# Graph attention on one core: scores, softmax and aggregation as one program with one ring of gathered rows

### What is the reference?

```python
for l in range(L):
    q = (x @ Wq[l] + bq[l]).reshape(N, H, D)
    k = (x @ Wk[l] + bk[l]).reshape(N, H, D)
    v = (x @ Wv[l] + bv[l]).reshape(N, H, D)
    a = (q[dst] * k[src]).sum(-1) * scale
    amax = jax.ops.segment_max(a, dst, num_segments=N)
    e = jnp.exp(a - amax[dst])
    denom = jax.ops.segment_sum(e, dst, num_segments=N)
    alpha = e / (denom[dst] + 1e-16)
    agg = jax.ops.segment_sum(alpha[:, :, None] * v[src], dst, num_segments=N).reshape(N, C)
    x = agg + (x @ Ws[l] + bs[l]) + enc
```

### Which lines change?

The three programs become one, `edge_attention`, without a barrier inside and without loops. GpSimd issues 664 gathers in one sequence, 332 k rows and then 332 v rows, into one ring of 28 buffers; a v gather waits only until its buffer's former row was multiplied or weighted. The one-hot matrix that the query matmuls take is no longer turned on TensorE: the indexing stage writes the slots' local destinations to DRAM as rows (`local_rows`), SyncE loads eight slots of them at a time to all partitions, and VectorE compares four slots at once with the partition's number. The products have 8 buffers in place of 16, the sums go into the scores directly, and the weights overwrite the scores. The q parts, the softmax's arrays, the base rows and the weighted rows share one space, the products, one-hots and the aggregate another; the PSUM tiles of the softmax are those of the scores. The softmax's own steps (left out below) are as before.

```diff
+USED = ET + NT - 1
...
+    T["local_rows"] = nc.dram_tensor("local_rows", (SLOTS, P), BF16).ap()
...
+                sp.wait_ge(kept_rows, len(blocks))
+                for b, n in blocks:
+                    sp.dma_start(T["local_rows"][b * P:b * P + n, :], local_rows[0:n, b, :]).then_inc(rows_out, 16)
+                sp.wait_ge(rows_out, 16 * len(blocks))
...
+                vec.wait_ge(flat, 1)
+                for b, n in blocks:
+                    vec.tensor_copy(local_rows[0:n, b, :], psl[0:n, b, :]).then_inc(kept_rows, 1)
...
+                pe.wait_ge(localised, 1)
+                for b, n in blocks:
+                    last = pe.transpose(psl[0:n, b, :], T["local"][:, b * P:b * P + n], T["ident"][:])
+                last.then_inc(flat, 1)
...
-def score_edges(nc, a, T, layer, k_dram, scores):
+def edge_attention(nc, a, T, layer, k_dram, v_dram, base_dram, q_space, y_space, scores):
...
+        B, V, R, NB = 4, 2, 8, 28
+        BATCHES = USED // B
+        PER_ROWS = 8
+        ring = m.sb("ring", [P, NB, C])
+        hot = m.sb("hot", [P, R, P])
...
+        prod = y_space[:, 0:2 * B * C].rearrange("p (i c) -> p i c", c=C)
+        cut = 2 * B * C
+        row_bytes = PER_ROWS * P // 2
+        rows_at = [y_space[:, cut + k * row_bytes:cut + (k + 1) * row_bytes].bitcast(BF16) for k in range(2)]
+        cut += 2 * row_bytes
+        hotT = [y_space[:, cut + k * B * P // 2:cut + (k + 1) * B * P // 2].bitcast(BF16) for k in range(2)]
...
+        agg = y_space[:, 0:NT * AW].rearrange("p (t w) -> p t w", w=AW)
...
+        x = q_space[:, 0:NT * C].rearrange("p (t c) -> p t c", c=C)
+        wv = q_space[:, 4 * RUN:4 * RUN + R * AW].rearrange("p (r w) -> p r w", w=AW)
+        psQ = [m.ps(f"psQ{i}", [P, C]) for i in range(B)]
+        psA = m.ps("psA", [P, 2, 2, C])
+        pst = [psQ[i][:].rearrange("p (k e) -> p k e", e=P) for i in range(2)]
...
+            @block.sync
+            def _(sp):
+                for k in range(-(-USED // PER_ROWS)):
+                    n = min(PER_ROWS, USED - k * PER_ROWS)
+                    if k >= 2:
+                        sp.wait_ge(hotT_ready, (k - 1) * (PER_ROWS // B))
+                    sp.dma_start(rows_at[k % 2][:, 0:n * P].rearrange("p (u e) -> p u e", u=n),
+                                 T["local_rows"][k * PER_ROWS:k * PER_ROWS + n, :].partition_broadcast(P)
+                                 ).then_inc(rows_in[k % 2], 16)
+                sp.wait_ge(stored, len(parts))
+                for t in range(NT):
+                    if t:
+                        sp.wait_ge(weighted, t * U)
+                    sp.dma_start(x[:, t, :], base_dram[t * P:(t + 1) * P, :]).then_inc(base_in, 16)
+                sp.wait_ge(base_in, 16 * NT)
+            @block.gpsimd
+            def _(pool):
+                for n in range(2 * USED):
+                    if n >= NB:
+                        if n - NB < USED:
+                            pool.wait_ge(multiplied, n - NB + 1)
+                        else:
+                            pool.wait_ge(weighted, n - NB - USED + 1)
+                        pool.sem_inc(started, 1)
+                    s = n % USED
+                    pool.indirect_dma_start(ring[:, n % NB, :], None, k_dram if n < USED else v_dram,
+                                            bass.IndirectOffsetOnAxis(ap=T["src"][:, s:s + 1], axis=0)
+                                            ).then_inc(landed[n % NB], 16)
+            @block.vector
+            def _(vec):
+                vec.memset(zeros[:], 0.0).then_inc(blank, 1)
+                vec.memset(scores[:, USED * H:], 0.0).then_inc(padded, 1)
+                def one_hots(j):
+                    k, at = divmod(j * B, PER_ROWS)
+                    if at == 0:
+                        vec.wait_ge(rows_in[k % 2], k // 2 * 16 + 16)
+                    if j >= 2:
+                        vec.wait_ge(queried, j * B - B)
+                    vec.tensor_scalar(hotT[j % 2], rows_at[k % 2][:, at * P:at * P + B * P], T["part"][:, 0:1], None,
+                                      ALU.is_equal).then_inc(hotT_ready, 1)
+                one_hots(0)
+                for j in range(BATCHES):
+                    if j < BATCHES - 1:
+                        one_hots(j + 1)
+                    if j >= 2:
+                        vec.wait_ge(reduced_act, (j - 1) * (B - V) * H)
+                    for i in range(B):
+                        s = j * B + i
+                        vec.wait_ge(landed[s % NB], s // NB * 16 + 16)
+                        vec.wait_ge(queried, s + 1)
+                        vec.tensor_tensor(prod[:, s % (2 * B), :], psQ[i][:], ring[:, s % NB, :],
+                                          ALU.mult).then_inc(multiplied, 1)
+                    vec.wait_ge(multiplied, j * B + V)
+                    at = j * B % (2 * B)
+                    vec.tensor_reduce(scores[:, j * B * H:(j * B + V) * H],
+                                      prod[:, at:at + V, :].rearrange("p i (h d) -> p i h d", h=H), AX.X,
+                                      ALU.add).then_inc(reduced, 1)
...
+                for s in range(USED):
+                    n = USED + s
+                    if s % 8 == 0:
+                        if s >= 16:
+                            vec.wait_ge(weighted, s - 8)
+                        end = min(s + 8, USED)
+                        vec.tensor_scalar(wt[:, s // 8 % 2, 0:end - s, :], weights[:, s:end, :], 1.0, None, ALU.mult
+                                          ).then_inc(staged, 1)
+                    if s >= R:
+                        vec.wait_ge(summed, s - R + 2)
+                    vec.tensor_scalar(hot[:, s % R, :], lane, local[:, s:s + 1], None, ALU.is_equal).then_inc(hots, 1)
+                    if s % B == 0:
+                        if s >= R:
+                            vec.wait_ge(summed, s + B + 1 - R)
+                        vec.tensor_scalar(wv[:, s % R:s % R + B, C:AW], weights[:, s:s + B, :], 1.0, None, ALU.mult
+                                          ).then_inc(beside, 1)
+                    if s % 8 == 0:
+                        vec.wait_ge(staged, s // 8 + 1)
+                    vec.wait_ge(landed[n % NB], n // NB * 16 + 16)
+                    vec.tensor_tensor(wv[:, s % R, 0:C].rearrange("p (h d) -> p h d", h=H),
+                                      ring[:, n % NB, :].rearrange("p (h d) -> p h d", h=H),
+                                      wt[:, s // 8 % 2, s % 8, :].unsqueeze(2).to_broadcast([P, H, D]),
+                                      ALU.mult).then_inc(weighted, 1)
+            @block.scalar
+            def _(act):
+                for j in range(BATCHES):
+                    for i in range(V, B):
+                        s = j * B + i
+                        act.wait_ge(multiplied, s + 1)
+                        for head in range(H):
+                            at = prod[:, s % (2 * B), head * D:(head + 1) * D]
+                            act.activation(at, at, ACT.Copy, accum_out=scores[:, s * H + head:s * H + head + 1]
+                                           ).then_inc(reduced_act, 1)
+                act.wait_ge(reduced_act, BATCHES * (B - V) * H)
+                act.wait_ge(reduced, BATCHES)
+                act.wait_ge(padded, 1)
...
+                for j in range(BATCHES):
+                    tiles = node_tiles(nc, pe, T, j * B, B)
+                    pe.wait_ge(hotT_ready, j + 1)
+                    for i in range(B):
+                        if j:
+                            pe.wait_ge(multiplied, j * B + i - B + 1)
+                        for k in range(3):
+                            last = pe.matmul(psQ[i][:], hotT[j % 2][:, i * P:(i + 1) * P],
+                                             one(qp[:, k, bass.ds(tiles[i], 1), :]), start=(k == 0), stop=(k == 2))
+                        last.then_inc(queried, 1)
+                pe.wait_ge(multiplied, USED)
...
+                for s in range(USED):
+                    if s % B == 0:
+                        tiles = node_tiles(nc, pe, T, s, B)
+                    d = tiles[s % B]
+                    pe.wait_ge(hots, s + 1)
+                    pe.wait_ge(beside, s // B + 1)
+                    pe.wait_ge(weighted, s + 1)
+                    pe.wait_ge(evicted, d + 1)
+                    for e, (lo, hi) in enumerate(halves):
+                        last = pe.matmul(psA[:, bass.ds(d % 2, 1), e, 0:hi - lo].rearrange("p o w -> p (o w)"),
+                                         hot[:, s % R, :], wv[:, s % R, lo:hi], start=False, stop=True,
+                                         skip_group_check=True)
+                    last.then_inc(summed, 1)
+        return agg, x
...
             for layer in range(LAYERS):
                 with ExitStack() as stack:
                     m = Memory(nc, stack, f"layer{layer}")
+                    q_space = m.sb("q_space", [P, 3 * NT * C // 2])
```

(231 more changed lines are left out.)

21 lines of the change are left out of this document (9 added, 12 removed).

### Where does the old version spend its time?

The page is one execution under the profiler, slowest core; times in us unless marked ns, Lnnn a source line. Parts: engine busy times, 40 slices in busy tenths (PEclk is TensorE's granted clock), DMA queues, the critical chain, the costliest instruction groups (busy, mean ns, idle before and its releaser), DMA issues. The chain is left out here.

```text
span 3562.9 us, 54565 instructions
## 1 busy us (share of the span) xinstructions
PE 2599.8 (73%) x11106; PEld 1799.4 (51%) x11107; DVE 2447.2 (69%) x4728; ACT 1286.6 (36%) x6512; POOL 1731.3 (49%) x1645
## 2 busy tenths in 40 slices
PE   1899767647777669966766677770778896289998
PEld 1687323225555548822322455550665664267776
DVE  6555888887777755588888777778343545855555
ACT  0101888860000010078887000002333321554444
POOL 0012777746777601177775577774002532444444
PEclk8899898979999979989998799995898998689999
DMA  3433777746777653367776477772204322211010
GB/s 114 166 115 111 209 210 210 209 125 199 224 221 224 182 188 115 108 193 209 209 209 170 148 224 221 223 219 68 94 0 130 106 94 81 98 36 36 35 42 28
DMA packets 195462, 517.07 MB, mean 145 GB/s; under 512 B 29816, under 2 KB 30690, under 8 KB 195374
## 3 DMA queue, kind: packets, MB, share of 16 engines
q0 software_dynamic: 107520, 352.41, 34.1%
q1 hardware_dynamic: 76334, 142.71, 11.5%
q10 hardware_dynamic: 11520, 20.98, 1.6%
HBM read 453.19 MB, written 62.79 MB: 145 GB/s over the span
## 5 line engine op out<-in xcount | busy, mean ns | idle before, releaser
L1121 PE MATMUL agg_psA<-agg_wv,agg_hot 128*128 128x264 f32 (+1 forms) x2688 | 656.8, 395 | 190.2 <-DVE agg_hot L1071 139.7
L761 POOL DMA_INDIRECT agg_vbuf<-v_rows,edges_src x672 | 637.1, 948 | 297.8 <-issue 178.0
L761 POOL DMA_INDIRECT score_kbuf<-k_rows,edges_src x672 | 637.8, 949 | 257.4 <-issue 164.7
L865 PE MATMUL score_psQ<-layer_q_parts,score_hotT 128*128 x2016 | 533.8, 421 | 190.5 <-DVE score_prod L829 138.6
L1121 PEld LDWEIGHTS agg_psA<-agg_wv,agg_hot 128*128 128x128 f32 x2688 | 488.4, 190 | 359.1 <-issue 296.9
L885 ACT ACTIVATE score_prod<-score_prod 128x64 f32<-128x64 f32 x2688 | 644.0, 242 | 52.7 <-DVE score_prod L829 52.0
L1081 DVE TENSOR_TENSOR agg_wv<-agg_vbuf,agg_wt 128x512 f32<-128x512 f32 x672 | 460.8, 686 | 169.0 <-DMA agg_vbuf<-v_rows,edges_src 158.2
L885 ACT ACTIVATION_READ_ACCUMULATOR score_prod<-score_prod 128x1 f32 x2688 | 505.2, 188 | 0.0
L829 DVE TENSOR_TENSOR score_prod<-score_psQ,score_kbuf 128x512 f32<-128x512 f32 x672 | 439.8, 687 | 91.7 <-DMA score_kbuf<-k_rows,edges_src 70.8
L102 PE MATMUL proj_psP<-proj_w,proj_xT 128*128 128x512 f32 x1920 | 454.1, 396 | 17.6 <-DVE proj_xT L703 9.1
L865 PEld LDWEIGHTS score_psQ<-layer_q_parts,score_hotT 128*128 128x128 bf16 x2016 | 211.9, 105 | 453.1 <-issue 305.2
(11 more groups left out here) (274 smaller groups left out, 3206.9 us busy)
## 6 DMA issues: line engine op xcount, KB each, us to landing
score_kbuf<-k_rows,edges_src POOLq DMA_INDIRECT x672, 3.6
agg_vbuf<-v_rows,edges_src POOLq DMA_INDIRECT x672, 3.7
proj_enc<-xn_rows SPq DMA_DIRECT2D x40, 256.0 KB
base_rows<-proj_enc SPq DMA_DIRECT2D x40, 256.0 KB, 2.0
k_rows<-proj_out ACTq DMA_DIRECT2D x40, 256.0 KB, 2.6
v_rows<-proj_out ACTq DMA_DIRECT2D x40, 256.0 KB, 2.1
layer_x<-base_rows SPq DMA_DIRECT2D x40, 256.0 KB
xn_rows<-index_x SPq DMA_DIRECT2D x5, 1024.0 KB, 4.3
```

The lines of the kernel that those rows point to most:

```text
L761: pool.indirect_dma_start(bufs[:, s % U, :], None, table, bass.IndirectOffsetOnAxis(ap=T["src"][:, s:s + 1], axis=0)).then_inc(landed[s % ...
L865: last = pe.matmul(psQ[i][:], hotT[:, j % 2, i, :], one(qp[:, k, bass.ds(d, 1), :]), start=(k == 0), stop=(k == 2))
L1121: last = pe.matmul(psA[:, bass.ds(d % 2, 1), e, 0:hi - lo].rearrange("p o w -> p (o w)"), hot[:, u, :], wv[:, u % R, lo:hi], start=False, ...
```

### How long did it take before?

| | |
|---|---|
| median of 3 runs | 3563.61 us (3562.41 to 3564.74) |
| the profiled execution | 3564.63 us, span 3562.9 us, granted clock 0.906 |
| busy | PE 2599.8 us (73%), PEld 1799.4, DVE 2447.2 (69%), ACT 1286.6 (36%), POOL 1731.3 (49%) |
| k gathers (L761) | 672, busy 637.8 us, 949 ns each, 3.6 us to landing |
| v gathers (L761) | 672, busy 637.1 us, 948 ns each, 3.7 us to landing |

### What happened to the run time?

The kernel now needs 2.4% less time.

3477.18 us median (3474.07 to 3478.2), against 3564.5 us of the kernel before in the same runs: a ratio of 0.9755, 95% interval 0.9744 to 0.9765. 87 us less were measured, 91 were forecast.

A forecast was written before the change was run, and what follows sets the result against it. GpSimd's row gathers, their number and its standstill between stages, were taken to bound both edge stages. Savings of 47 us a layer, 94 us for two, less about 3 us for indexing, gave 3473 us, between 3455 and 3500.

The forecast's parts named there:

- The pace: Both edge stages: GpSimd's row gathers bind at 1.254 us each, while VectorE's multiply takes 687 ns a row and idles.
- Eight gathers fewer a layer: Score and aggregation passes: four padding slots go from each, 2 x 4 x 1.254 = 10.0 us a layer.
- 28 v gathers during the softmax: Between the stages: 28 v gathers run in the 47.3 us GpSimd stood still, 35.1 us a layer.
- some 10 us of idling before a full ring: After the 28 v gathers: GpSimd idles some 10 us until the first weighted row frees a buffer.
- The barriers: Softmax's last weight copies to first weighted row: two block ends with barriers go, about 2 us.
- The indexing stage: Indexing stage: writing the new rows of local indices costs about 3 us, once.
- The danger: Score stage: fewer product buffers and straight-line programs make consumers lag, 1.45 us a row, about 3600 us; slower given 0.04.

### Why was the prediction right, and which of its terms were not?

**Main cause: GpSimd's row gathers set the end of each layer, and the change lets them run through the softmax and removes eight of them.** With the v gathers held until the softmax was done, the kernel took 3534.5 us, with the empty slots put back 3501.8 us, and with both 3562.4 us, against 3477.2 us for the change and 3565.4 us for the kernel before: these two things are all of the gain that can be measured. In the changed kernel GpSimd no longer stands still at all: 663 steps of 1.251 us (as the 331 steps between k gathers took 414.0 us) and 13.4 us for four lengthened gathers make 842.8 us from the first k to the last v gather of a layer, and 842.5 and 842.4 were measured, against 887.2 and 887.9 before.

- *The pace (gathers bind, at 1.254 us each; the consumers are faster): right.* Before and after, a gather followed the last by 1.25 us: after the change 281 gathers took 350 us in the scores and 256 took 320 us in the aggregation, 1.25 us each. Beside them VectorE still waits for landed rows, 70.2 us of 350 in the scores.
- *Eight gathers fewer a layer, 10.0 us: right.* Put back, they lengthened the time from the first k to the last v gather by 10.9 and 11.0 us in the two layers.
- *28 v gathers during the softmax, worth 35 us a layer, and then some 10 us of idling before a full ring: mis-sized, and its picture was wrong.* 25 had started by the time the first row was weighted, and there was no idling. In place of the idle time stands a loss that the sum didn't have: while VectorE ran the softmax's two scans (5.76 us each) and two scalar_tensor_tensor operations (3.02 us each), four gathers took 5.45 + 5.48 + 3.48 + 2.75 = 17.2 us in place of 3.8, 13.4 us a layer. The early start was worth 29.7 us a layer, by the run that held it back.
- *Why the total came out all the same.* The loss fell into the time that GpSimd would have idled. An estimate from the rows of the kernel after: with no gather lengthened, the 28th v gather ends at 795.2 us and the 29th starts at about 805.4, 0.8 us after the first row is weighted (the lag in the run named next), so GpSimd idles the 10 us of the forecast. The 29th started at 808.99. So the lengthened gathers cost some 3.6 us a layer and not 13.4. A run points the same way: with most of one input of the scans in PSUM, the gathers beside that part took 0.95 us again, GpSimd waited 5.44 us for the first weighted row, and a layer's gathers were done 2.5 us sooner, though the scans had cost their two gathers 9.0 us. 47 us a layer were forecast and 45 measured. The mechanism of the gain was foreseen; that the loss left out of the sum and the idle time put into it largely cancelled is luck.
- *The barriers, 2 us from the last copies of the weights to the first weighted row: too low for that stretch, about right for GpSimd, and hardly to be seen in the end.* From the end of the last copy to the start of the first weighting it was 4.8 us before (808.4 to 813.1) and 0.5 us after (803.4 to 803.9); 2.4 us of the 4.8 were VectorE's wait for the first v row, which after the change had long landed. With the v gathers held and the empty slots back, GpSimd went from the last k gather to the first v gather in 45.6 and 45.5 us in the two layers, where it took 47.3 and 48.1 before. That kernel's time is 0.9994 of before, with an interval that holds 1.
- *The indexing stage, 3 us more: mis-sized, 0.3 to 0.8.* The load of the projection behind it started at 92.93 us before, at 93.27 after the change, and at 93.46 to 93.77 in the four other kernels with the same indexing code. The first k gather came 2.9 us later than before, but in these five kernels it came at 342.5 to 345.2 us, so the projection in between moves by that much from one to the next.
- *The danger (consumers that fall behind the gathers, at 1.45 us a row, 3600 us) did not come.* The products have half as many buffers, and the query matmuls still take 423 ns at a granted clock of 0.90 (0.92 before). But 70 comparisons of 380 ns replace 280 of 280 ns, and VectorE's work in 350 us of the scores falls from 309 to 276 us.

The Trainium skill, in "SBUF — State Buffer", section "Who interferes with whom", says that a VectorE instruction with two inputs in SBUF contends with a GpSimd instruction that reads SBUF, and that one with at most one input there, outside certain faster modes, does not. The runs agree as far as they go: 5.45 us for a gather beside the scan with both inputs in SBUF, 0.95 us beside the scan with one in PSUM. No run moved the input without changing its type from bf16 to f32 as well.

### What carries over to other kernels?

Where one engine issues all the transfers and paces two stages, count its issues and the time that it stands still between the stages; here, lightening the other engines brought nothing that could be measured. A prefetch through a shared ring is worth the gap only as far as the ring is long and the issuing engine is undisturbed in the gap: look at what else runs there. Here empty slots were paid in full by the engine that issues them.

### What was not expected of the hardware?

A gather on GpSimd, whose offsets lie in SBUF, did not end as long as VectorE ran a scan or a scalar_tensor_tensor with both inputs in SBUF that had begun before it: it ended 0.75 us after the scans' ends (778.97 and 784.76, gathers done at 779.72 and 785.51) and 0.8 us after the others. The gather that started 0.19 us ahead of the first scan took its usual 0.95 us. VectorE isn't slowed: the scans take 5.76 us with gathers beside them and without. With one input in PSUM, and f32 in place of bf16, the same scan leaves the gathers at 0.95 us; which of the two differences counts stays open. Before the change no gathers ran beside these operations, so its trace could not show it.
